# Local attention on Trainium2: a table that orders each engine's work, one value projection per block, token shift on ScalarE

## The diff under test

Each part of a step now has a time in a table, and the sorted times give the order of every engine's work. The values are projected once per block, for the block's own 128 tokens; ScalarE copies the result to the tile of the second window whole, and its two halves of 64 rows crosswise to the first-window tiles of this block and of the next. For the first window the scores' keys are read with their two halves swapped, and the mask is built to match. The value tiles have four buffers instead of three. The shifted tokens are made by ScalarE instead of VectorE, up to some six steps ahead of their projection.

```diff
 NB = T // P
-NBV = 3
+NBV = 4
 NT1 = 8
-PROJ, MUL, TURN_QK, SCORE, WEIGH, OUT = 9, 8, 5, 3, 2, 1
 NW = B * NU
+HALVES = 2 * B
+LOCAL_STEPS = {
+    "add": -18.2,
+    "scale0": -16.9,
+    "shift": -16.5,
+    "scale1": -15.65,
+    "project": -11.5,
+    "square": -10.1,
+    "rotate": -9.3,
+    "sum_sq": -9.05,
+    "turn_qk": -8.0,
+    "inverse_norm": -7.9,
+    "clip": -7.1,
+    "values": -6.9,
+    "keep_qk": -6.9,
+    "scores": -5.8,
+    "keep_crossed": -5.25,
+    "keep_values": -4.8,
+    "turn": -3.5,
+    "shift_max": -3.4,
+    "exps": -3.1,
+    "weigh": -2.2,
+    "keep_turned": -2.0,
+    "turn_out": -0.5,
+    "normalise": -0.2,
+    "att_out": 0.1,
+    "keep_out": 1.0,
+    "add_att": 1.9,
+}
+PER_BLOCK = ("shift", "inverse_norm", "clip", "scale0", "scale1", "values", "keep_values", "keep_crossed")
+
+
+def local_order():
+
+    steps = []
+    for name, at in LOCAL_STEPS.items():
+        if name in PER_BLOCK:
+            steps += [(2 * blk + at, name, blk) for blk in range(NW // 2)]
+        elif name in ("att_out", "add_att"):
+            steps += [(NU // 2 * (half + 1) - 1 + at, name, half) for half in range(HALVES)]
+        else:
+            steps += [(s + at, name, s) for s in range(NW)]
+    return [step[1:] for step in sorted(steps, key=lambda step: step[0])]
 
 
...
+        half_masks = mask[:].rearrange("p a (i r) (x s) -> p a i r x s", i=2, x=2)
...
+                pool.wait_ge(made2, 7)
+                pool.memset(V[WIN:P, 0, 0, :, 0:HD], 0.0).then_inc(made2, 1)
...
+                    for x in range(2):
+                        for half in range(2):
+                            pool.wait_ge(made2, 8 + 4 * r + 2 * x + half)
+                            m = half_masks[half * WIN:(half + 1) * WIN, :, :, r, x].rearrange("p a i s -> p (a i) s")
+                            sign = 1 if r != x else -1
+                            pool.affine_select(out=m, in_=m, compare_op=ALU.is_ge, fill=MASKED, base=0,
+                                               pattern=[[0, 4], [sign, WIN]], channel_multiplier=-sign).then_inc(made2, 1)
...
+                def task(name, i, l):
+                    if name == "add":
+                        add(l * NW + i)
+                    elif name in ("scale0", "scale1"):
+                        scale(l * NW + 2 * i + (1 if name == "scale1" else 0))
...
                 for l in range(NL2):
-                    n0 = l * NW
-                    for w in range(-PROJ, NW):
-                        if w % 2 == 1 and 0 <= w + MUL < NW:
-                            scale(n0 + w + MUL - 1)
-                            scale(n0 + w + MUL)
-                        if w + PROJ < NW:
-                            add(n0 + w + PROJ)
+                    for name, i in order:
+                        task(name, i, l)
...
-                def values(v):
-                    blk, r = v // 2, v % 2
-                    if v >= 1:
-                        pe.wait_ge(v_cp, v)
-                    lo = blk % NB * P + r * WIN
+                def values(blk):
+                    pe.wait_ge(h_v, 2 * blk + 2)
+                    if blk >= 1:
+                        pe.wait_ge(v_cp, blk)
+                        pe.wait_ge(vx_cp, blk)
+                    lo = WIN + blk % NB * P
                     pe.matmul(ps[:, 1], hT[:, lo:lo + P], wv[:], start=True, stop=True).then_inc(v_mm, 1)
 
...
                         for r in range(2):
                             lo = u * P + r * WIN
+                            keys = kT[:, 2 * (g % 2) + i, lo:lo + P]
+                            if r == 0:
+                                keys = keys.rearrange("p (x s) -> p x s", x=2)[:, ::-1]
                             pe.matmul(ps[:, 4 + g % 2, (2 * i + r) * P:(2 * i + r + 1) * P], qbd[:, blk % 2, 2 * (g % 2) + i, r],
-                                      kT[:, 2 * (g % 2) + i, lo:lo + P], start=(i == 0 and r == 0), stop=False, skip_group_check=True)
+                                      keys, start=(i == 0 and r == 0), stop=False, skip_group_check=True)
                     pe.matmul(ps[:, 4 + g % 2], identb[:], mask[:, 0 if u == 0 else 1].rearrange("p a s -> p (a s)"),
                               start=False, stop=True, skip_group_check=True).then_inc(s_mm, 1)
...
                         pe.wait_ge(on_v, g)
-                    pe.wait_ge(v_cp, 2 * blk + 2)
+                    pe.wait_ge(v_cp, blk + 1)
+                    pe.wait_ge(vx_cp, blk + 1)
                     for i in range(2):
                         for hh in range(2):
...
                     mm.then_inc(wo_mm, 1)
 
-                def attend(l):
+                def task(name, i, l):
                     n0 = l * NW
-                    for w in range(-PROJ, NW):
-                        if w + PROJ < NW:
-                            project(n0 + w + PROJ, l, w == -PROJ)
-                        if 0 <= w + WEIGH < NW:
-                            turn(n0 + w + WEIGH)
-                        if 0 <= w + SCORE < NW:
-                            scores(n0 + w + SCORE)
-                        if 0 <= w + TURN_QK < NW:
-                            turn_qk(n0 + w + TURN_QK)
-                        if 0 <= w + WEIGH < NW:
-                            weigh(n0 + w + WEIGH)
-                        if w >= 0 and w % (NU // 2) == NU // 2 - 1:
-                            attention_out(l, (n0 + w) // (NU // 2))
-                        if 0 <= w + TURN_QK < NW:
-                            values(n0 + w + TURN_QK)
-                        if 0 <= w + OUT < NW:
-                            turn_out(n0 + w + OUT)
+                    if name == "project":
+                        project(n0 + i, l, i == 0)
+                    elif name == "turn":
+                        turn(n0 + i)
+                    elif name == "scores":
+                        scores(n0 + i)
+                    elif name == "turn_qk":
+                        turn_qk(n0 + i)
+                    elif name == "weigh":
+                        weigh(n0 + i)
+                    elif name == "values":
+                        values(n0 // 2 + i)
+                    elif name == "turn_out":
+                        turn_out(n0 + i)
+                    elif name == "att_out":
+                        attention_out(l, l * HALVES + i)
 
                 def feed_forward(l, r):
...
                         last.then_inc(qk_a, 1)
 
-                def keep_values(v):
-                    blk, r = v // 2, v % 2
-                    act.wait_ge(v_mm, v + 1)
+                def made_values():
+                    return ps[:, 1].rearrange("p (h d) -> p h d", h=8)
+
+                def keep_values(blk):
+                    act.wait_ge(v_mm, blk + 1)
                     if blk >= NBV:
                         act.wait_ge(pv_mm, 2 * (blk - NBV) + 2)
-                    act.activation(V[:, blk % NBV, r, :, 0:HD], ps[:, 1].rearrange("p (h d) -> p h d", h=8), ACT.Copy).then_inc(v_cp, 1)
+                    act.activation(V[:, blk % NBV, 1, :, 0:HD], made_values(), ACT.Copy).then_inc(v_cp, 1)
+
+                def keep_crossed(blk):
+                    act.wait_ge(v_mm, blk + 1)
+                    if blk >= NBV - 1:
+                        act.wait_ge(pv_mm, 2 * (blk - NBV + 1) + 2)
+                    last = act.activation(V[0:WIN, blk % NBV, 0, :, 0:HD], made_values()[0:WIN], ACT.Copy)
+                    if blk % NB < NB - 1:
+                        last = act.activation(V[WIN:P, (blk + 1) % NBV, 0, :, 0:HD], made_values()[WIN:P], ACT.Copy)
+                    last.then_inc(vx_cp, 1)
 
...
                     act.activation(oT[:, 2 * (g % 2):2 * (g % 2) + 2, u * P:(u + 1) * P],
                                    ps[:, 3, 0:2 * P].rearrange("p (i t) -> p i t", i=2), ACT.Copy).then_inc(ot_cp, 1)
 
-                def attend(l):
+                def shift_tokens(blk):
+                    b, u = blk // NB % B, blk % NB
+                    lo = WIN + u * P
+                    if blk >= NB:
+                        act.wait_ge(v_mm, blk - NB + 1)
+                    act.activation(hT[0:HD, lo:lo + P], xw[0:HD, b * T + u * P:b * T + (u + 1) * P], ACT.Copy).then_inc(h_v, 1)
+                    skip = 1 if u == 0 else 0
+                    act.activation(hT[HD:P, lo + skip:lo + P], xw[HD:P, b * T + u * P + skip - 1:b * T + (u + 1) * P - 1],
+                                   ACT.Copy).then_inc(h_v, 1)
+
+                def task(name, i, l):
                     n0 = l * NW
-                    for w in range(-PROJ, NW):
-                        if w % 2 == 1 and 0 <= w + MUL < NW:
-                            inverse_norm((n0 + w + MUL) // 2)
-                        if w + PROJ < NW:
-                            square(n0 + w + PROJ)
-                        if 0 <= w + WEIGH < NW:
-                            keep_turned(n0 + w + WEIGH)
-                        if 0 <= w + TURN_QK < NW:
-                            keep_qk(n0 + w + TURN_QK)
```

(111 more changed lines are left out.)

## The computation

```python
def shift_token(t):                       # the second half of the features comes from the token before
    t1, t2 = jnp.split(t, 2, axis=-1)
    t2 = jnp.pad(t2, ((0, 0), (1, 0), (0, 0)))[:, :-1]
    return jnp.concatenate([t1, t2], axis=-1)

def _layer(x, ...):                       # run for l in range(2)
    h = shift_token(x)
    q, k, v = jnp.split(h @ wqkv, 3, axis=-1)      # 8 heads of 64
    q = l2norm(q) * qs
    k = l2norm(k) * ksc
    q, k = rotary_xpos(q, k)
    o = local_attention(q, k, v)
    x = x + o @ wo
    ...                                   # feed-forward part

def local_attention(q, k, v):             # WINDOW = 64
    bk, bv = look_around(bk), look_around(bv)      # keys of the window before, then of the window itself
    sim = jnp.einsum('bhwid,bhwjd->bhwij', bq * 8.0, bk)
    mask = (i < j) | (i > j + WINDOW) | (j == -1)
    sim = jnp.where(mask, -jnp.finfo(sim.dtype).max, sim)
    attn = jax.nn.softmax(sim, axis=-1)
    return jnp.einsum('bhwij,bhwjd->bhwid', attn, bv)
```

## Baseline

| | before |
|---|---|
| median time | 3142.97 us |
| profiled execution | 3143.46 us, span 3141.7 us |
| TensorE busy | 2609.6 us (83%) |
| VectorE busy | 2283.9 us (73%) |
| ScalarE busy | 1769.7 us (56%) |
| GpSimd busy | 792.0 us (25%) |
| granted TensorE clock, mean | 0.924 of full speed |

### Its profile

One profiled execution on the slowest core, in us unless ns is written; L12 is line 12 of the kernel. 1 busy time (PEld: TensorE's weight loads), 2 busy tenths in 40 slices (PEclk: granted clock), 3 DMA queues, 4 the chain that ended last, 5 costly groups with the idle time before them and its releaser, 6 DMA issues. The chain is left out here.

```text
span 3141.7 us, 36589 instructions
## 1 busy us (share of the span) xinstructions
PE 2609.6 (83%) x12232; PEld 1141.1 (36%) x12232; DVE 2283.9 (73%) x3182; ACT 1769.7 (56%) x3094; POOL 792.0 (25%) x520
## 2 busy tenths in 40 slices
PE   7667866759999888999886789999999999897886
PEld 2222222226565435665532122432342243233332
DVE  6999699957776446667534899789879988981345
ACT  5334633436665525666544287688668767865453
POOL 3678167843333004333202001001000100000121
PEclk7888878879999989999998699999999999999998
DMA  2222122210000000000001001000000100001000
GB/s 90 87 89 92 44 94 87 101 35 1 1 1 1 29 7 1 1 1 1 1 0 33 38 20 37 16 32 29 29 15 21 43 16 32 8 2 34 14 13 14
DMA packets 28833, 95.16 MB, mean 30 GB/s; under 512 B 5588, under 2 KB 6720, under 8 KB 26048
## 3 DMA queue, kind: packets, MB, share of 16 engines
q1 hardware_dynamic: 28080, 90.81, 8.2%
q10 hardware_dynamic: 576, 2.10, 0.2%
HBM read 81.49 MB, written 11.40 MB: 30 GB/s over the span
## 5 line engine op out<-in xcount | busy, mean ns | idle before, releaser
L1600 ACT ACTIVATE d_PT<-d_ps 128x512 f32<-128x512 f32 x1024 | 569.5, 595 | 187.4 <-PE d_ps L1538 182.0
L1813 DVE TENSOR_REDUCE d_mx<-d_ps 128x1 f32<-128x1024 f32 x512 | 608.9, 1218 | 55.5 <-PE d_ps L1488 51.1
L1538 PE MATMUL d_ps<-d_QS,d_KS 128*128 128x512 bf16 x1024 | 371.5, 387 | 57.6 <-ACT d_PT L1600 42.8
L222 PE MATMUL m_ps<-m_hC,m_ident 128*128 128x512 f32 x512 | 310.4, 744 | 102.2 <-POOL m_hC L216 92.7
L1488 PE MATMUL d_ps<-d_KS,d_QS 96*128 96x512 bf16 x1024 | 328.9, 405 | 43.0 <-ACT d_qf L1637 17.3
L414 ACT ACTIVATE m_ps<-m_dt,m_neg_a 128x512 f32<-128x512 f32 x256 | 176.5, 691 | 321.8 <-DVE m_hs L568 213.6
L1549 PE MATMUL d_ps<-d_PT,d_Vd 128*9 128x512 f32 x2048 | 271.3, 602 | 0.7 <-ACT d_PT L1600 0.7
L781 POOL TENSOR_TENSOR l_t<-l_t 128x512 f32<-128x512 f32 x128 | 162.4, 1269 | 411.9 <-DVE l_t L1102 411.9
L216 POOL TENSOR_TENSOR m_hC<-m_hs,m_Cs 128x1024 f32<-128x1024 f32 x86 | 211.2, 2460 | 196.0 <-DVE m_hs L568 182.0
L1538 PEld LDWEIGHTS d_ps<-d_QS,d_KS 128*128 128x128 bf16 x1024 | 93.9, 97 | 390.1 <-ACT d_PT L1600 330.5
L814 PE MATMUL l_ps<-l_wqk,l_hT 128*128 128x512 f32 x256 | 148.6, 664 | 93.0 <-DVE l_hT L1086 84.6
(11 more groups left out here) (316 smaller groups left out, 4755.5 us busy)
## 6 DMA issues: line engine op xcount, KB each, us to landing
m_Cs<-m_scratch_c SPq DMA_DIRECT2D x64, 512.0 KB, 3.8
m_xpad<-m_scratch_b SPq DMA_DIRECT2D x32, 512.0 KB, 4.7
d_KS<-d_scratch_qk SPq DMA_DIRECT2D x16, 576.0 KB
d_QS<-d_scratch_qk SPq DMA_DIRECT2D x48, 192.0 KB
d_scratch_qk<-d_shared SPq DMA_DIRECT2D x24, 256.0 KB, 3.2
xT<-in_xT SPq DMA_DIRECT2D x4, 512.0 KB, 3.6
l_tab<-in_l_tables SPq DMA_DIRECT2D x2, 1024.0 KB, 4.8
summed<-d_shared ACTq DMA_DIRECT2D x4, 512.0 KB, 2.6
```

The lines of the kernel that those rows point to most:

```text
L222: mm = pe.matmul(out[:, c * HALF:(c + 1) * HALF], lhsT, rhs(c), start=start, stop=stop)
L1538: pe.matmul(ps[:, e % 2], KS[:, h, kb * P:(kb + 1) * P], QS[:, h, c * HALF:(c + 1) * HALF], start=True, stop=True).then_inc(st_mm, 1)
L1600: act.activation(PT[:, n % 2, e // 2, e % 2 * HALF:(e % 2 + 1) * HALF], ps[:, e % 2], ACT.Exp).then_inc(exp_a, 1)
L1813: dve.tensor_reduce(mx[:, k:k + 1], slot(*job), AX_X, ALU.max).then_inc(empties(*job), 1)
```

## Timing with the edit

The edit saved 5.3% of the run time.

The changed kernel takes 2976.8 us (median of four runs, 2972.58 to 2980.48) against 3142.68 us before: the ratio is 0.9471, 95% interval 0.9455 to 0.9488, 166 us less. The prediction was 3058 us.

What follows compares the result with a forecast made beforehand. The prediction took TensorE to bound the kernel: from 3143 us, 72 for removed projections and 17 for shifted-token waits come off, and 4 for the longer fill is added, giving 3058 us, range 3025 to 3090.

Steps and rivals of the forecast that it cites:

- TensorE sets the pace, busy 37.5 of 40 us: In the steady stretch TensorE, at full clock, bounds the 5.82 us step; VectorE has 28.1 and ScalarE 24.1 us of work.
- Half of the value projections are worth 71.9 us, their durations: On TensorE, 128 of 256 value projection instructions (143.8 us) fall away, nearly all off the end: 0.56 us per step.
- The waits for shifted tokens give 17 us: TensorE's projection waits for VectorE's shifted tokens, up to 48 us; other waits give back more than half, leaving 17 us.
- ScalarE pays 0.55 us per step but stays below TensorE: Per block, one more copy and two shifts on ScalarE, 1.1 us; about 4.1 of 5.2 us, still below TensorE.
- The strongest way to the other side: In-order ScalarE makes TensorE wait 0.6 us or more in 128 steps for PSUM copies: about 3150 us; slower's chance 0.04.
- The fill gets 2 us longer per layer: At each layer's start, the first projection stands 11.5 instead of 9 steps ahead, taking 2 us per layer off the gain.

Runs made afterwards that it cites:

- the late shift on VectorE: Changed kernel with the shifted tokens made by VectorE, right behind the sum of squares of the step before their projection, new order otherwise kept: 3072.6 us.

## Review

### Why the prediction was wrong

**The main cause.** The gain comes from the order. With the new table replaced by the old order and everything else of the change kept, the kernel took 3180.5 us; with the table, 2976.8 us: 203.7 us from reordering the same instructions. That is more than the whole gain of 166 us (3142.7 to 2976.8), because in the old order the rest of the change cost 38 us. The kernel before went at the pace of a ring between two in-order queues, 5.29 to 5.68 us a turn: exponential, value copy, output copy and square on ScalarE, then rotation, sum of squares, maximum and subtraction on VectorE, and the next exponential 0.04 us after the subtraction. One turn in eight took 8.13 us, as the value copy in it also waited 2.34 us for TensorE, which was at the output projection. Moving only the value copy and the output copy behind the square, in the kernel before, gave 3104.6 us, 36 us less with the same work. Taking half of the value projections away there, with no third copy added (the kernel then computes other values, with the same instructions otherwise), left the turns at 5.28, 5.68 and 8.13 us, save where the clock fell. In the new table the maximum stands ahead of the rotation and the square ahead of the exponential; with these three places moved back the changed kernel took 3272.3 us, though by a wider ring that also ran through TensorE, and with a granted clock of 0.91 instead of 0.99.

**"TensorE sets the pace, busy 37.5 of 40 us": this is the step that failed.** The forecast of 3058 us, with a range of 3025 to 3090, took the matmuls removed off TensorE's time and let everything else follow; the reordering had no term in its sum. A busy share of 94% was read as the limit, but it was the recorded time of matmuls that a ring of other engines let through. A float32 matmul of 128x512 is recorded with 0.59 us where the next can start after 0.43, so a short gap behind it doesn't show as idle. With the values projected twice in the new order, the same number and shapes of matmuls took 40.91 us per eight steps instead of 46.71: at least 5.8 us were slack, where the trace before shows about 2.9 us as idle. The decisive lines were in that trace, the exponential waiting for the subtraction in nearly every step (70.1 us of 320, 54 times) and the rotation for the square (53.0 us, 54 times). In the new order TensorE is the limit, at 40.00 of 40 us.

**"Half of the value projections are worth 71.9 us, their durations": wrong in size, and it holds only in the new order.** Projecting the values twice in the changed kernel cost 52.6 us, 0.83 us per block, against the 1.12 that the forecast had taken from the recorded busy time. The Trainium skill says in TensorE: Matmul & The Clock Gate, section Back-to-back issue gap, that sustained work is governed by the spacing of matmuls, not by the latency of one; the trace agrees, with 0.43 us from one to the next where each is recorded with 0.59. In the old order the single projection gained nothing: alone in the kernel before, with the third value copy that it needs, it gave 3189.8 us, 47 us slower. The third copy lay in the ring and took 0.64 us per block; the projection did not.

**"The waits for shifted tokens give 17 us": mis-sized, and it depends on the order.** In the old order, with the values projected once, taking the shift off VectorE left eight steps at 50.32 us (50.10 with it), since the ring waited anyway. In the new order the late shift on VectorE costs 95.8 us, and 35.3 us even when it is made as early as ScalarE makes it.

**"ScalarE pays 0.55 us per step but stays below TensorE": right in the new order,** where it is busy 34.5 of 40 us, and the trace shows no wait of TensorE for it from 720 to 960 us. In the old order the same work lay in the ring. The strongest way to the other side had been that TensorE waits 0.6 us per step for ScalarE's copies out of single PSUM banks, "about 3150 us"; 0.6 us in 128 steps on top of 3058 gives 3135, not 3150. Its direction came true in the old order (3180.5 us), but by ScalarE's place in the ring and not by a wait for a bank.

**"The fill gets 2 us longer per layer": wrong.** The first residual addition comes 10.8 us earlier after the first projection (79.9 instead of 90.7), although the projection stands 11.5 instead of 9 steps ahead: the steps in the fill are shorter too. The first projections stand 4.2 us apart; before, every other one waited 3.7 us for the shifted tokens, and they stood 5.0 us apart in the mean.

Left open: what the whole table gives with the work of the kernel before left as it was, which of its other distances matter, and how much of the last 3.5 us per eight steps between the two orders (44.43 with two copies moved, 40.91 in the new order with the shift on ScalarE, with two value projections each) belongs to which wait. That was not tried.

### What to carry to other kernels

When several engines each work through a fixed order, look for the loop that closes through their queues: start at a wait that occurs in every step, follow its releaser back through what stands ahead of it in that engine's queue, and add up the turns over a whole period, as one in eight may differ. If they make up the time of the period, that ring is the limit, whatever the busiest engine's share is; here, work taken from an engine outside it gained nothing, while a copy added inside it cost its full length. Reordering queues so that a turn spans several steps adds no work, and the value of every other change has to be priced after that, not before; price a matmul by its spacing in a full queue, not by its recorded duration.

### What the runs showed of the hardware

- Small VectorE copies of 64x128 float32 in SBUF took 0.21 and 0.23 us in the kernel before (medians of 64), where the timeline at 834 us shows GpSimd idle beside them, and 0.69 and 1.20 us (medians of 64) when they were made early in the new order, where GpSimd ran a tensor operation at the same time; ScalarE did the same copies in 0.30 and 0.31 us throughout. The Trainium skill, SBUF — State Buffer, section Who interferes with whom, states that VectorE and GpSimd share a pair of ports as an exclusive lock, which a tensor-scalar copy can take, and that ScalarE never waits for it; the trace agrees with both halves.
- The granted clock fell in some of the kernels in which TensorE waited. In the old order with half of the value projections and no third copy, a clock of 1.00 in the steady part became 0.63 in a stretch of 4 us, before which TensorE had idled 1.82 us, and the eight matmul instructions of the scores took 1.91 instead of 1.06 us. Having fewer matmuls does not by itself bring this about: the old order with everything else of the change has as few and kept 1.00 from 720 to 1000 us. What decides it was not tested.
